# Fourteen copies within DRAM move from ScalarE's instruction stream to SyncE's

**Profiler page.** The page is one execution under the profiler, slowest core; times in us unless marked ns, Lnnn a source line. Parts: engine busy times, 40 slices in busy tenths (PEclk is TensorE's granted clock), DMA queues, the critical chain, the costliest instruction groups (busy, mean ns, idle before and its releaser), DMA issues.

```text
span 433.4 us, 7613 instructions
## 1 busy us (share of the span) xinstructions
PE 361.6 (83%) x2611; PEld 302.2 (70%) x2629; DVE 278.5 (64%) x583; ACT 197.4 (46%) x576; POOL 167.6 (39%) x140
## 2 busy tenths in 40 slices
PE   4499899840039889999899999979999889999995
PEld 3477678630038778889887899878888646776674
DVE  2969788920027986866987675897777853443445
ACT  2357866300023766635566734568731134434430
POOL 2846853400023854325666243587220073110002
PEclk9989999985559999999999999999999989999999
DMA  7980001089990000010000001006966859999912
GB/s 250 386 270 3 2 2 50 0 270 314 295 282 2 2 32 2 0 49 2 0 30 0 0 0 48 2 0 235 406 264 215 325 189 404 408 413 409 418 66 97
DMA packets 31090, 66.53 MB, mean 154 GB/s; under 512 B 2548, under 2 KB 21588, under 8 KB 31064
## 3 DMA queue, kind: packets, MB, share of 16 engines
q1 hardware_dynamic: 17512, 50.66, 31.1%
q10 hardware_dynamic: 12784, 12.91, 9.6%
q0 software_dynamic: 768, 2.62, 1.7%
HBM read 62.76 MB, written 14.96 MB: 179 GB/s over the span
## 4 chain that ended last, share of the span: by engine, by line
PE 50%; DVE 26%; ACTq 9%; issue 7%; ACT 5%; POOL 1%; DMA 1%; DVEq 0%; SPq 0%; POOLq 0%
PE bank L1378 8%; PE bank L1575 7%; PE bank L1308 6%; PE bank L1363 6%; PE bank L1616 5%; PE bank L1336 3%; PE bank L1627 3%; ACTq L683 3%; DVE nmax L867 3%; ACT area L587 3%; PE bank L1397 2%; PE bank L1352 2%; DVE mixing L889 2%; DVE area L854 2%; DVE split_s L895 2%
## 5 line engine op out<-in xcount | busy, mean ns | idle before, releaser
L1308 PE MATMUL bank<-h_cur,weights 128*128 128x256 f32 x480 | 71.7, 306 | 42.2 <-ACT rotation L564 37.1
L1308 PEld LDWEIGHTS bank<-h_cur,weights 128*128 128x128 f32 x480 | 65.6, 208 | 47.9 <-ACT rotation L564 37.5
L478 POOL TENSOR_TENSOR rotation<-rotation 128x512 f32<-128x512 f32 x40 | 56.0, 1401 | 100.0 <-ACT rotation L564 99.7
L587 ACT ACTIVATE area<-bank,nmax 128x128 f32<-128x128 f32 (+1 forms) x128 | 52.3, 422 | 32.2 <-DVE nmax L867 32.1
L563 ACT ACTIVATE rotation<-bank 64x512 f32<-64x512 f32 x40 | 23.8, 595 | 77.3 <-DVE area L854 39.4
L490 POOL TENSOR_TENSOR area<-area,rinv 128x512 f32<-128x512 f32 x32 | 36.7, 1169 | 43.9 <-DVE rinv L873 43.9
L1378 PE MATMUL bank<-weights,split_s 128*128 128x256 f32 x384 | 50.7, 287 | 1.5 <-DVE split_s L895 1.3
L1378 PEld LDWEIGHTS bank<-weights,split_s 128*128 128x128 f32 x384 | 47.8, 193 | 3.5 <-issue 2.8
L860 DVE TENSOR_TENSOR area<-area,rotation 128x512 f32<-128x512 f32 x16 | 13.9, 870 | 43.6 <-POOL rotation L478 43.2
L1363 PE MATMUL bank<-mixing 128*128 128x512 f32 x144 | 37.3, 403 | 0.3 <-DVE mixing L889 0.3
L867 DVE TENSOR_REDUCE nmax<-bank 128x2 f32<-128x512 f32 (+1 forms) x48 | 31.9, 678 | 6.5 <-PE bank L1336 6.5
(11 more groups left out here) (149 smaller groups left out, 643.1 us busy)
## 6 DMA issues: line engine op xcount, KB each, us to landing
slots<-w_down SPq DMA_DIRECT2D x11, 768.0 KB, 14.2
slots<-in_w_gate SPq DMA_DIRECT2D x11, 704.0 KB, 10.7
slots<-in_w_up SPq DMA_DIRECT2D x11, 704.0 KB, 12.2
w_down<-in_w_down_a ACTq DMA_DIRECT2D x2, 1536.0 KB, 9.6
w_down<-in_w_down_a ACTq DMA_DIRECT2D x4, 768.0 KB, 12.7
w_down<-in_w_down_b ACTq DMA_DIRECT2D x2, 1280.0 KB, 13.1
rotation<-w_down SPq DMA_DIRECT2D x3, 768.0 KB, 15.1
rotation<-in_w_gate SPq DMA_DIRECT2D x3, 704.0 KB, 10.8
```

What stands on the lines that cost most here:

```text
L478: nc.gpsimd.tensor_tensor(swap_s[:, r % 2], swap_s[:, r % 2], sin.unsqueeze(1).to_broadcast([P, 2, SEQ]), ALU.mult).then_inc(sin_done, 1)
L587: last = nc.scalar.activation(dst[:, g % 2, h, :], scores[:, n * w:(n + 1) * w], ACT.Exp, bias=nmax[:, g % 2, col:col + 1], accum_out=psum ...
L1308: last = mm(dst[:, i * SEQ:(i + 1) * SEQ], by_feature(k)[:, u, c, h * HD:(h + 1) * HD], h_cur[:, v, c, :], start=(c == u == v == 0), stop= ...
```

**Timings so far.**

| | before |
|---|---|
| time, median of 3 runs | 434.51 us (433.99 to 435.49) |
| profiled execution: time / span | 435.23 us / 433.4 us |
| TensorE matmul busy | 361.6 us (83%) |
| VectorE busy | 278.5 us (64%) |
| ScalarE busy | 197.4 us (46%) |
| GpSimd busy | 167.6 us (39%) |
| mean granted TensorE clock | 0.948 |
| chain that ended last | PE 50%, DVE 26%, ACTq 9%, issue 7%, ACT 5% |
| DMA queue q1 / q10 | 50.66 MB / 12.91 MB |

**Computes.**

```python
h = layernorm(x) * (1 + ca) + sa                 # x: 4 rows of 256 tokens, 256 features
x = x + ga * attention(h)                        # 16 heads of 128, 4 KV heads, window 129, rotary
h = layernorm(x) * (1 + cb) + sb
# per row: softmax router, top 6 of 64 experts; per expert at most 32 tokens
y = einsum('eci,eih->ech', silu(buf @ w_gate) * (buf @ w_up), w_down)   # w_down: 64 x 176 x 256
x = x + gb * (weighted sum of y + shared expert(h))
```

**Change tried.** The function `lay_down` moves from ScalarE's stream, between row 0 and row 1, to SyncE's, behind the last load of the dense weights and ahead of the wait for `mod_rows`. The copies, their order, sizes and semaphore stay the same.

```diff
@@ SyncE, behind the loads of the dense weights
             sp.dma_start(swd_s[0:SM[2], 2, :], sw_down[256:SHARED, :]).then_inc(in_tail, 16)
 
+            def lay_down():
+                n = P - 2 * REST
+                for k in range(PER // 2):
+                    even, odd = ...
+                    main_even, main_odd = ...
+                    rest = w_down[:, :, (PER + k) * D:(PER + k + 1) * D]
+                    sp.dma_start(main_even[:, 0:IA], even[0]).then_inc(down_laid, 16)
+                    sp.dma_start(main_even[:, IA:], even[1][:, 0:P - IA]).then_inc(down_laid, 16)
+                    sp.dma_start(rest[:, P - REST:], even[1][:, P - IA:]).then_inc(down_laid, 16)
+                    sp.dma_start(main_odd[:, 0:IA - REST], odd[0][:, REST:]).then_inc(down_laid, 16)
+                    sp.dma_start(main_odd[:, IA - REST:], odd[1]).then_inc(down_laid, 16)
+                    sp.dma_start(rest[:, 0:REST], odd[0][:, 0:REST]).then_inc(down_laid, 16)
+                sp.wait_ge(sentinels, 4)
+                for k in range(PER // 2):
+                    rest = w_down[:, REST:P - REST, (PER + k) * D:(PER + k + 1) * D]
+                    sp.dma_start(rest.rearrange("g p d -> p g d"),
+                                  zero_s[0:n].bitcast(F32).unsqueeze(1).to_broadcast([n, GROUPS, D]))\
+                       .then_inc(down_laid, 16)
+
+            lay_down()
+
@@ ScalarE
-            def lay_down():
-                ...
-                    act.dma_start(main_even[:, 0:IA], even[0]).then_inc(down_laid, 16)
-                ...
             for k in range(LOW_POOL):
                 split_high(k)
             row_step(0, False)
-            lay_down()
             with act.Fori(1, BATCH - 1) as b:
                 row_step(b, True)
```

More of the change, by code:

```diff
@@ L384, in _ @@
             sp.dma_start(swd_s[0:SM[2], 2, :], sw_down[256:SHARED, :]).then_inc(in_tail, 16)
+            def lay_down():
+                n = P - 2 * REST
+                for k in range(PER // 2):
+                    even, odd = [[w[:, :, (2 * k + e) * D:(2 * k + e + 1) * D] for w in (w_down_a, w_down_b)]
+                                 for e in range(2)]
+                    main_even, main_odd = [w_down[:, :, (2 * k + e) * D:(2 * k + e + 1) * D] for e in range(2)]
+                    rest = w_down[:, :, (PER + k) * D:(PER + k + 1) * D]
[12 more added lines that the diff above has]
+            lay_down()
             def load_gate_up(u, g):
```

**Forecast.** ScalarE's instruction stream was taken as the limit around the change. From 434.5 us, 35.4 for the block and 1.6 for the clock came off and 1.5 was added: 399.0 us, in 8 of 10 cases 395.5 to 404.0 us.

**Outcome.** New time over old: 0.918, so faster.

| | before | after |
|---|---|---|
| time, median of 4 runs each | 434.25 us (433.18 to 435.49) | 398.61 us (398.11 to 400.0) |
| ratio | | 0.918 (95% interval 0.915 to 0.922) |
| profiled execution: time / span | 435.23 / 433.4 us | 398.11 / 396.3 us |
| TensorE matmul busy | 361.6 us (83%) | 356.3 us (90%) |
| VectorE busy | 278.5 us (64%) | 277.8 us (70%) |

The account below looks back on a forecast made before the run.

Parts of the forecast that it names:

- The block: Between rows 0 and 1: without ScalarE's fourteen copy issues, row 1's first swap starts near 89.3 us, 35.4 us earlier.
- TensorE's clock: At row 1's restart after the standstill: the slow matmuls at clock 0.50 go away, gaining 1 to 2.5 us.
- What it adds: Under row 0: instruction fetches may wait behind the copies, which fill the DMA engines until about 66 us; charged 1 to 2 us.
- SyncE's next duty: Store and reload of the modulation rows, begun at 63.8 us before, may come 5 to 10 us later, with slack.
- The way to a slower kernel: Row 0: instruction fetches or modulation reload stuck behind the copies, for instance 40 us, giving 437 us; chance of slower 0.02.

**Why the prediction was right.**

It said 399.0 us, and 398.61 us was measured. The main cause: fourteen DMA issues stood in ScalarE's stream between the last activation of row 0 and the first swap of row 1, from 86.50 to 124.4 us, and the whole kernel waited for that swap; with the issues in SyncE's stream the swap starts at 88.96 us instead of 124.68 us. That is 35.7 us of the 37.1 us by which the span of the profiled execution fell (433.4 to 396.3 us). Two variants of the kernel show that ScalarE's standing is the cause and not the transfers: with SyncE issuing the same copies at the same time as ScalarE had, the kernel takes 398.95 us although the DMA engines are full under row 1; and with the copies under row 0 but ScalarE kept for 39.6 us with useless activations at the boundary, it takes 438.18 us without any traffic there.

Point by point:

- The block. The prediction read the end of the standstill off VectorE's read of the bank, 89.3 us, and made it 35.4 us. The swap came at 88.96 us, a shift of 35.7 us, of which some 0.5 us is that row 0 itself ended at 86.00 instead of 86.50 us. Without that, the block gave 35.2 us, so the 35.4 us are right to 0.3 us either way. It is less than the 37.9 us of issuing, since ScalarE must wait 2.36 us for VectorE at this place in any case.
- TensorE's clock. The prediction counted a gain of 1.6 us (1 to 2.5 us) for the restart at half clock that goes away. The first swap of row 1 and SyncE's load of the next modulation row, near the end of row 1, lie 67.5 us apart before (124.68 to 192.2) and 66.3 us after (88.96 to 155.3): 1.2 us. The restart's 24 matmuls became shorter by 2.45 us (5.49 to 3.04), but only half of that reached the end of row 1; that the work of ScalarE, GpSimd and VectorE between the batches hides the rest is a reading of the timeline and was not tested. Before, the granted clock was still 0.50 (1.2 GHz) until 132 us, 6.1 us behind TensorE's restart at 125.92 us, and then 1.00. With ScalarE kept by activations it was 1.00 again some 3 us behind the restart, and the same stretch was only 0.25 us longer than after the change (66.55 against 66.3 us): the cost differs with how long the half clock lasts. The copies' last traffic, until 130 us, lies in the same microseconds before; with full DMA engines and TensorE running the stretch was 66.3 us too (89.19 to 155.46 us), which speaks against it as the cause. The Trainium skill (TensorE: Matmul & The Clock Gate, Part 1) says that a gate halves the clock of an array that has been idle; the trace agrees, with 0.50 in both standstills, that of the kernel before and that of ScalarE's useless activations.
- What it adds. The prediction charged 1 to 2 us for instruction fetches that might wait behind the copies. This step failed, and it was a guess with no row behind its size: with no copies at all the kernel takes 398.84 us, and row 0's last activation on ScalarE starts at 86.00 us with the copies under it and at 86.55 us without them. No cost of the copies can be seen.
- SyncE's next duty. The prediction had the store and reload of the modulation rows 5 to 10 us late, queued behind the copies. The reload was issued at 68.49 instead of 65.56 us, 2.9 us late. SyncE ended its copies at 62.9 us, in time for the rows to store; the delay lies between the store and the reload, 5.2 us instead of 1.7 us, while the last copies ran. With 3.8 us to land, the reload is there by 72.3 us, 22.8 us ahead of its first reader at 95.05 us. That reader is a product on VectorE, at 133.28 us before; the 135.9 us that the prediction gave is the start of the sum behind it.
- The time. The terms that the runs bear out, 35.7 + 1.2 + 0.2 us further on, make the 37.1 us of the profiled spans. The medians differ by only 35.6 us, since the profiled execution before was 1.0 us above its median (435.23 against 434.25 us) and the one after 0.5 us below (398.11 against 398.61 us). Without its charge of 1.5 us the prediction would have said 397.5 us, 1.1 us too low. That its 399.0 us came within 0.4 us is luck, as the charge that was not there made good for this spread; that it named the block and its size is not luck.
- The way to a slower kernel, row 0 stalled by the copies for up to 40 us, did not happen: TensorE was busy 31.95 us from 50 to 86 us with the copies and 31.96 us without them.

**What to carry to other kernels.**

An engine that computes should not issue a long run of large DMAs between two things that others wait for: the issues are not counted as busy, but here the engine took nothing else for the 37.9 us in which it handed them over. Look in the chain for an engine with a "q", and compare the sum of its issues with the idle time that the engine has there anyway; here 37.9 us against 2.4 us. The cure is the stream of an engine that has nothing else to do, and then the time at which the copies run may be free, as here, as long as that engine's own next duty has slack: with the copies issued late, SyncE's next store came 4.1 us later, and the kernel took 398.95 us all the same.

**What the runs showed of the hardware.**

- How long an issue takes depends on what was issued before it. The two copies of zeros took 4.91 us behind twelve large copies and 0.91 us with no transfers ahead of them. On SyncE the fourteen took 37.3 us (25.58 to 62.9 us), on ScalarE 37.9 us, where the transfers, 12.6 MB at the 303 GB/s of the kernel before, take 41.5 us by this estimate. The Trainium skill (DMA: Bandwidth & Descriptors, Issuing engines are not separate DMA queues) says that issuing from several engines saves only the time that it takes a sequencer to initiate the DMA, "which is usually small relative to the DMA itself". The runs do not contradict the first half: the rate did not depend on the issuer, 314 GB/s for SyncE's late copies and 303 GB/s for ScalarE's, though no run shares the copies between two engines. The second half does not hold for this row of copies, whose issues took almost as long as the transfers.
- Full DMA engines cost this computation nothing that can be seen: at 335 GB/s and at 7 GB/s, TensorE was busy 18.84 and 18.93 us of the 20 us from 30 to 50 us, and with the copies moved from row 0 to row 1 the kernel took 398.95 instead of 398.61 us.
- Half a TensorE clock after a standstill cost less than the matmuls grew: 2.45 us in the first batch alone, against 1.2 us of the row, where it lasted 6.1 us behind the restart; and 1.49 us against 0.25 us, where it lasted some 3 us.
